# A transformer's expert router: raw gate scores, the attention mask added by TensorE, and a top-48 found in two halves

### Which function is being tuned?

```python
# latent attention: causal softmax over the 6 tokens of an image, per head
# expert layer, on x = layernorm(h):
xf = x.reshape(-1, d)                          # 384 x 256
k = int(bs * CAPACITY) // n                    # 384 / 8 = 48 tokens per expert
scores = (jnp.tanh(xf @ gate_w.T) + 1.0) * 0.5
vals, idx = jax.lax.top_k(scores.T, k)         # per expert, over all 384 tokens
y = _layernorm(xf[flat_idx], ln_gamma, ln_beta)
...                                            # two matmuls with a gelu between, per expert
out = xf.at[flat_idx].add(o * kept_w)
```

### Which lines change?

1. The gate is applied to the raw h: DVE subtracts each expert's mean weight from the gate (`gate_w`), which takes the place of subtracting a token's mean; the reciprocal root enters as the scale of the Tanh. For that `ternary_mean` gains two matmuls and `ternary_scale` two small operations. `turn_h` takes the place of `turn_x(3, g)` and waits for h alone. The gate's product now has tokens on partitions (96 x 8), so `turn_gate` turns the Tanh to rows.
2. The second normalisation is formed in closed form: POOL derives scale and shift from the first statistics (`shift_again`, five dependent operations per group), and `norm_again` moves from POOL to ACT. `norm(3, g)`, `twice_normed(g)` and `rs_tokens(4, g)` go.
3. The causal mask is written into PSUM by a PE matmul (`att_mask`), and the scores are accumulated onto it; `att_shift` keeps two DVE passes.
4. Orders on all engines change as shown.
5. The six rounds run on the two halves of the tokens side by side, one on partitions 0 to 7 and one on 32 to 39, each 192 long, without the last replace. The 48 best of one half are reversed, and the larger of each pair is kept; the least of these is the cut. PE turns the cut, DVE marks scores above and scores equal to the cut, and PE counts both in token order with four matmuls.

```diff
         def ternary_mean():
             mm(bank[0][:, 0:1], mean_m, w_abs, start=True, stop=True).then_inc(s("w_mean_done"), 1)
+            for k in range(KC):
+                i = mm(bank[0][:, E8:2 * E8], mean_m, lw["gate"][:, k, :], start=(k == 0), stop=(k == KC - 1))
+            i.then_inc(s("w_mean_done"), 1)
...
+        def att_mask(g):
+            pe.wait_ge(s("lt_dve"), 2 * g + 1)
+            mm(bank[4 * g][0:AR, 0:2 * GT].rearrange("q (i n) -> q i n", n=4 * T), ident[0:AR, 0:AR],
+               causal.unsqueeze(1).to_broadcast([AR, GI // 2, 4 * T]), start=True, stop=False, skip_group_check=True)
...
+        def turn_h(g):
+            pe.wait_ge(s(f"h_ready{g}"), 3)
...
         def gate_scores(g):
+            pe.wait_ge(s("w_chain"), 5)
             pe.wait_ge(s(f"xT_ready{g}"), 4)
-            for k in range(KC):
-                i = mm(bank[4 * g + 2][0:E8, 0:GT], lw["gate"][:, k, :], xT[:, g, k, :],
+            for u in range(TG):
+                for k in range(KC):
+                    i = mm(bank[4 * g + 2][0:TR, u * E8:(u + 1) * E8], xT[:, g, k, u * TR:(u + 1) * TR],
+                           gate_w[:, k, :], start=(k == 0), stop=(k == KC - 1))
...
         head_products(0)
-        keep_warm(7, 2)
         keep_warm(7, 1)
+        att_mask(0)
         att_scores(0)
...
         head_products(1)
+        keep_warm(0, 1)
+        att_mask(1)
+        att_scores(1)
         latent_out(0)
-        att_scores(1)
-        keep_warm(3, 5)
-        turn_x(3, 0)
-        keep_warm(3, 1)
-        gate_scores(0)
+        keep_warm(3, 3)
         spread_att(1, 0)
...
-        keep_warm(3, 3)
+        keep_warm(3, 2)
         latent_out(1)
-        keep_warm(3, 7)
-        turn_x(3, 1)
+        turn_h(0)
         keep_warm(3, 1)
+        turn_h(1)
+        gate_scores(0)
         gate_scores(1)
-        pe.wait_ge(s("halved"), G)
+        turn_gate(0)
+        keep_warm(3, 1)
+        turn_gate(1)
+        keep_warm(3, 1)
+        pe.wait_ge(s("halved"), 2 * G)
...
-        keep_warm(3, 15)
...
+        keep_warm(3, 9)
         pe.wait_ge(s("valT_ready"), 1)
-        pe.wait_ge(s("top"), 2 * TOP_ROUNDS + 1)
+        pe.wait_ge(s("top"), CUT_AT)
+        pe.transpose(bank[4][:, 0:E8], cut_row, ident[0:E8, 0:E8]).then_inc(s("cut_turned"), 1)
+        keep_warm(3, 1)
...
         def att_shift(g):
...
-            tt(flat_a, a4(bank[4 * g][0:AR, 0:2 * GT]),
-               causal.unsqueeze(1).to_broadcast([AR, GI // 2, 4 * T]), ALU.add).then_inc(s("att_chain"), 1)
-            dve.tensor_reduce(st(0, g), a3(0, g), AX.X, ALU.max).then_inc(s("att_chain"), 1)
-            tt(a3(1, g), a3(0, g), bc(st(0, g)), ALU.subtract).then_inc(s("att_chain"), 1)
...
+            dve.tensor_reduce(st(0, g), scored, AX.X, ALU.max).then_inc(s("att_chain"), 1)
+            tt(a3(1, g), scored, bc(st(0, g)), ALU.subtract).then_inc(s("att_chain"), 1)
...
         heads_out(1)
-        add_mixed(0)
         att_shift(1)
-        norm(3, 0)
         att_norm(1)
-        twice_normed(0)
         weigh(1, 0)
...
         sum_keys(1, 5)
+        add_mixed(0)
+        add_mixed(1)
         halve(0)
-        add_mixed(1)
-        norm(3, 1)
-        twice_normed(1)
+        halve_row(0)
         halve(1)
...
+        for n in range(TOP_ROUNDS):
...
+            dve.max(m8[:, n, :], src).then_inc(s("top"), 1)
+            if n == 0:
+                halve_row(1)
+            if n + 1 < TOP_ROUNDS:
...
+                dve.match_replace(work8[n % 2], m8[:, n, :], src, -1.0).then_inc(s("top"), 1)
...
+        dve.tensor_copy(m8_turned, best[1][:, ::-1]).then_inc(s("top"), 1)
+        tt(m8_turned, best[0], m8_turned, ALU.max).then_inc(s("top"), 1)
+        dve.tensor_reduce(cut8[:, 0:1], m8_turned, AX.X, ALU.min).then_inc(s("top"), 1)
+        dve.tensor_copy(cut_row, cut8[:, 0:1].to_broadcast([E8, P])).then_inc(s("top"), 1)
+        dve.wait_ge(s("valT_ready"), 1)
+        dve.wait_ge(s("cut_turned"), 1)
+        tt(maskT[:, 0], valT, cut, ALU.is_gt).then_inc(s("top"), 1)
+        tt(maskT[:, 1], valT, cut, ALU.is_equal).then_inc(s("top"), 1)
```

On ACT, and then on POOL (`shift_again` runs per group behind `rs_tokens(3, 0)` and `rs_tokens(3, 1)`):

```diff
         xT_out(3, 0)
+        xT_out(3, 1)
+        gate_out(0)
+        gate_out(1)
+        norm_again(0)
+        norm_again(1)
         with_norm(1, 0)
-        gate_out(0)
-        xT_out(3, 1)
-        gate_out(1)
         with_norm(1, 1)
         act.wait_ge(s("vals_turned"), 1)
         ac(valT, bank[5][:, 0:UT * E8].rearrange("p (t e) -> p t e", e=E8), ACT.Copy)\
             .then_inc(s("valT_ready"), 1)
...
+        def shift_again(g):
+            pool.tensor_tensor(t_sq[0:TR, sl], t_rs[0:TR, sl], t_rs[0:TR, sl], ALU.mult).then_inc(s("again"), 1)
...
+            pool.tensor_scalar(t_again[0:TR, sl], t_sq[0:TR, sl], -EPS, 1.0 + EPS, ALU.mult, ALU.add)\
+                .then_inc(s("again"), 1)
...
+            rsqrt(t_again[0:TR, sl], t_sq[0:TR, sl], "again", parts=TR)
...
+            pool.tensor_tensor(t_s2[0:TR, sl], t_rs[0:TR, sl], t_sq[0:TR, sl], ALU.mult).then_inc(s("again"), 1)
...
+            pool.tensor_tensor(t_d2[0:TR, sl], t_nm[0:TR, sl], t_s2[0:TR, sl], ALU.mult)\
+                .then_inc(s("again"), 1)
```

More of the change, by code:

```diff
@@ L249, in build @@
         o = U
-        val8 = carve(bench, o, TOK, parts=E8); o += TOK
-        work8 = [carve(bench, o + i * TOK, TOK, parts=E8) for i in range(2)]; o += 2 * TOK
-        sel8 = work8[1]
+        val8 = carve(bench, o, GT, parts=2 * QUAD)
+        work8 = [carve(bench, o + (i + 1) * GT, GT, parts=2 * QUAD) for i in range(2)]
+        cut_row = carve(bench, o + 3 * GT, P, parts=E8)
+        vals = carve(bench, o + 3 * GT + P, TOK, parts=E8); o += 3 * TOK
+        assert 3 * GT + P + TOK <= 3 * TOK
+        of_half = lambda v, g: v[QUAD * g:QUAD * g + E8]
         ow = U
@@ L934, in _ @@
+            pe.wait_ge(s("top"), CUT_AT + 3)
+            mm(order[:, :, 2, :], every[0:P, 0:P], sumT[:, 0:2, :], start=False, stop=False, skip_group_check=True)
+            pe.wait_ge(s("top"), CUT_AT + 4)
+            mm(order[:, 1, :, :], every[0:P, 0:P], sumT[:, 2, :].unsqueeze(1).to_broadcast([P, UT, E8]),
+               start=False, stop=True, skip_group_check=True).then_inc(s("ranked"), 1)
             pe.wait_ge(s("moved"), 16 * MOVES)
@@ L1249, in ternary_scale @@
                 ts(w_scale[:, 2:3], w_scale[:, 0:1], -0.5, None, ALU.mult).then_inc(s("w_chain"), 1)
+                ts(gate_mean, bank[0][:, E8:2 * E8], float(C), None, ALU.mult).then_inc(s("w_chain"), 1)
+                dve.wait_ge(s("w_chain"), 4)
+                tt(gate_w, lw["gate"], gate_mean.unsqueeze(1).to_broadcast([P, KC, E8]), ALU.subtract)\
+                    .then_inc(s("w_chain"), 1)
             def ternary_weight():
@@ new lines, in _ @@
+            best = [of_half(m8, g).rearrange("p r c -> p (r c)") for g in range(G)]
+            dve.wait_ge(s("top"), 2 * TOP_ROUNDS - 1)
+            dve.tensor_copy(m8_turned, best[1][:, ::-1]).then_inc(s("top"), 1)
+            dve.wait_ge(s("top"), 2 * TOP_ROUNDS)
+            tt(m8_turned, best[0], m8_turned, ALU.max).then_inc(s("top"), 1)
+            dve.wait_ge(s("top"), 2 * TOP_ROUNDS + 1)
+            dve.tensor_reduce(cut8[:, 0:1], m8_turned, AX.X, ALU.min).then_inc(s("top"), 1)
+            dve.wait_ge(s("top"), 2 * TOP_ROUNDS + 2)
@@ L1800, in gate_out, with norm_again @@
                 act.wait_ge(s("gate_done"), g + 1)
-                ac(work8[0][:, g * GT:(g + 1) * GT], bank[4 * g + 2][0:E8, 0:GT], ACT.Tanh)\
-                    .then_inc(s("gate_tanh2"), 1)
+                act.wait_ge(s(f"t_rs_ready{g}"), 4)
+                for u in range(TG):
+                    t = TG * g + u
+                    ac(gate_tok[0:TR, t, :], bank[4 * g + 2][0:TR, u * E8:(u + 1) * E8], ACT.Tanh,
+                       scale=t_rs[0:TR, t:t + 1]).then_inc(s("gate_tanh2"), 1)
+            def norm_again(g):
+                act.wait_ge(s("again"), 5 * (g + 1))
+                for t in range(TG * g, TG * (g + 1)):
+                    ac(xh2[0:TR, t, :], h[0:TR, t, :], ACT.Identity, bias=t_d2[0:TR, t:t + 1],
+                       scale=t_s2[0:TR, t:t + 1]).then_inc(s("xh2_ready"), 1)
             groups = range(G)
@@ L2028, in rs_and_shift @@
                     .then_inc(s("shift_ready"), 1)
-            def norm_again(g):
-                pool.wait_ge(s(f"t_rs_ready{g}"), 5)
-                for n in groups:
-                    pool.wait_ge(s(f"h_ready{n}"), 3)
-                for t in range(TG * g, TG * (g + 1)):
-                    pool.tensor_scalar(xh2[0:TR, t, :], xn[0:TR, t, :], t_mv[0:TR, t, 0:1], t_rs[0:TR, t:t + 1],
-                                       ALU.subtract, ALU.mult).then_inc(s("xh2_ready"), 1)
             def bias_base(g):
@@ L2190, in constants @@
         "mask": f(mask), "mask_cut": f(mask_cut), "causal": f(causal),
-        "slots": f(np.tile(np.arange(1, SW + 1), (P, 1))), "spread": f(spread), "heads8": f(heads8),
```

(1 more changed line is left out.)

118 lines of the change are left out of this document (63 added, 55 removed).

### What does the profiler show before the change?

One profiled execution on the slowest core, in us unless ns is written; L12 is line 12 of the kernel. 1 busy time (PEld: TensorE's weight loads), 2 busy tenths in 40 slices (PEclk: granted clock), 3 DMA queues, 4 the chain that ended last, 5 costly groups with the idle time before them and its releaser, 6 DMA issues.

```text
span 232.0 us, 3985 instructions
## 1 busy us (share of the span) xinstructions
PE 218.9 (94%) x1442; PEld 174.7 (75%) x1442; DVE 136.5 (59%) x424; ACT 71.2 (31%) x178; POOL 59.7 (26%) x118
## 2 busy tenths in 40 slices
PE   8999999999969999999999999999979899999995
PEld 6888888889958787779678877887758664655673
DVE  2697567576567565568567558668669525231212
ACT  2124232185667445214223320223030043130310
POOL 1044562366521132030241411221085140000000
PEclk9999999999999999999999999999999889999999
DMA  6999446930000000059999980000002205783002
GB/s 175 349 349 394 175 111 178 440 161 1 3 0 1 3 0 3 0 186 418 429 262 349 429 370 4 3 0 1 3 1 69 68 3 131 318 350 107 0 0 68
DMA packets 9747, 34.31 MB, mean 148 GB/s; under 512 B 1280, under 2 KB 3840, under 8 KB 7424
## 3 DMA queue, kind: packets, MB, share of 16 engines
q1 hardware_dynamic: 9728, 34.07, 40.8%
HBM read 32.88 MB, written 0.39 MB: 143 GB/s over the span
## 4 chain that ended last, share of the span: by engine, by line
PE 79%; DVE 14%; issue 3%; ACT 2%; POOL 1%; DVEq 0%; POOLq 0%
PE bank L442 18%; PE bank L999 6%; PE bank L973 6%; PE bank L664 5%; PE bank L566 4%; PE bank L673 4%; PE bank L544 3%; PE bank L591 3%; PE bank L431 3%; PE bank L941 3%; PE bank L725 2%; PE bank L736 2%; PE bank L454 2%; PE bank L1006 2%; PE bank L467 2%
## 5 line engine op out<-in xcount | busy, mean ns | idle before, releaser
L442 PE MATMUL bank<-desk,bench 118*126 118x256 f32 x190 | 43.7, 383 | 0.0
L442 PEld LDWEIGHTS bank<-desk,bench 118*126 118x126 f32 x190 | 35.5, 191 | 5.0
L431 PE MATMUL bank<-zeros 128*128 128x256 f32 x124 | 33.4, 405 | 1.1 <-POOL small L1932 1.1
L1937 POOL TENSOR_TENSOR small<-small 96x2 f32<-96x2 f32 (+2 forms) x15 | 9.9, 662 | 67.1 <-DVE small L1269 48.7
L431 PEld LDWEIGHTS bank<-zeros 128*128 128x128 f32 x124 | 23.1, 199 | 4.5 <-POOL small L1932 1.1
L1697 ACT ACTIVATE attic<-bank,cols 128x126 f32<-128x126 f32 x38 | 15.2, 452 | 14.0 <-PE bank L454 13.9
L1053 DVE TENSOR_REDUCE bench<-bench 118x70 f32<-118x630 f32 x19 | 14.7, 798 | 5.8 <-DMA bench<-patches 5.8
L1690 ACT ACTIVATE desk<-bank 126x256 f32<-126x256 f32 x19 | 7.3, 382 | 25.1 <-PE bank L442 21.9
L1945 POOL TENSOR_TENSOR small<-small 126x1 f32<-126x1 f32 x19 | 10.5, 565 | 16.3 <-DVE small L1059 11.4
L664 PE MATMUL bank<-bench,layw 128*128 128x192 f32 x72 | 13.1, 331 | 0.5 <-ACT bench L1753 0.4
L664 PEld LDWEIGHTS bank<-bench,layw 128*128 128x128 f32 x72 | 11.6, 190 | 1.5 <-ACT bench L1753 1.3
(11 more groups left out here) (197 smaller groups left out, 408.6 us busy)
## 6 DMA issues: line engine op xcount, KB each, us to landing
attic<-experts SPq DMA_DIRECT2D x10, 1024.0 KB, 8.7
desk<-experts SPq DMA_DIRECT2D x6, 1024.0 KB, 17.4
bench<-patches SPq DMA_DIRECT2D x19, 315.0 KB, 4.5
desk<-tokenizer_w SPq DMA_DIRECT2D x4, 576.0 KB, 5.8
layw<-layer_w SPq DMA_DIRECT2D x1, 2184.0 KB, 11.5
attic<-bias SPq DMA_DIRECT2D x8, 256.0 KB, 11.9
cons<-constants SPq DMA_DIRECT2D x1, 1258.0 KB, 5.6
desk<-conv_w SPq DMA_DIRECT2D x5, 128.0 KB, 3.4
```

What stands on the lines that cost most here:

```text
L431: mm(bank[b][:, 0:C], zeros[:, 0:P], zeros[:, :], start=True, stop=True)
L442: i = mm(conv_bank[t % 2][0:TP, 0:C], xt[t % XRING][0:KP, k, :], convw[0:KP, k, :], start=(k == 0), stop=(k == KX - 1))
L1937: pool.tensor_tensor(rs, var, half[0:parts, 0:rs.shape[1]], ALU.pow).then_inc(s(name), 1)
```

### What were the times without the change?

| | us |
|---|---|
| median of 3 runs (lowest, highest) | 234.01 (233.98, 235.32) |
| the profiled execution | 233.83 |
| its span, first to last instruction | 232.0 |
| mean granted TensorE clock in it | 0.991 of 2.4 GHz |

### What did the forecast say?

The prediction took a chain through PE, the latent attention's DVE passes and the rounds up to the picks as the bound. From 233.83 us, 0.44 - 1.6 - 1.5 + 0.15 = -2.5 gave 231.3, range 229.6 to 232.9.

### Did it help?

Faster: a run takes 1.3% less time than it did.

The changed kernel takes **231.61 us** (median of 20 runs, 229.09 to 234.00), the kernel before 233.82 (20 runs, 232.40 to 235.94). The ratio is 0.987, with a 95% interval of 0.984 to 0.990: faster by 1.3%, and 0.3 us from the forecast of 231.3. Ratios leave disturbed executions out on both sides, so that they need not be the quotient of the medians.

| mean granted clock | changed kernel, us (runs) | kernel before, us (runs beside the experiments) |
|---|---|---|
| 1.00 | 229.09 to 229.23 (3) | 232.27 to 233.19 (14) |
| 0.991 to 0.993 | none | 232.73 to 235.04 (25) |
| 0.984, 0.985 | 229.85 to 231.79 (10) | 233.99 to 236.45 (7) |
| 0.977, 0.978 | 232.29 to 233.28 (3) | 235.31 to 236.40 (4) |
| 0.971 | 233.47 to 234.00 (4) | none |

The account below looks back on a forecast made before the run.

Parts of the forecast that it names:

- Part 1: Column means of the gate, near 104 us: two more matmuls on PE, +0.44 us, ends 0 and +0.8.
- Part 2: Latent attention, mask by PE: one DVE pass less per group and group 1's scores earlier, -1.6 us in sum.
- Rival 4: Attention gain in group 1 stays hidden behind PE, 0.8 us less gained, or rounds do not shrink: 232.1, chance 0.13.
- Part 3: From group 1's add to the first pick: 13.55 us instead of 15.07, -1.5, `valT` 1.3 later than the cut.
- before each a gap of 0.15: POOL's second normalisation: a 0.15 us gap before each of five dependent operations, within 2.49 per group.
- Rival 1: Before the picks, the cut decides if POOL's dependent steps or ACT's queue are 1.3 us faster: 230.0, chance 0.15.
- the rounds do not shrink: Rounds of max and replace stay as long: cut 11.9 us after the add, 0.7 later than `valT`; 232.1.
- Part 4: TensorE clock before and in the gather: falls again, rank stage perhaps slow too, +0.15 us; gather keeps its old 1.7.
- rival 2: In the gather the clock does not fall, or rises early: 0.9 to 1.7 us less, about 230, chance 0.12.
- rival 3: At the gather the clock rises late, a low stretch longer than 3.45 us costs 0.9: 232.2, chance 0.18.
- rival 5: Clock low from the gather into the first expert's matmuls: 234.8 us with three stretches, 236.5 with four; chance 0.05.

Follow-up runs that it names:

- the gate-means run: Changed kernel with the gate's column means moved behind `states(0)` in place of one keep-warm, DVE's centering later: 230.53 us, ratio 0.982 to the kernel before.
- the long rounds: Changed kernel with the six rounds over all 384 tokens again, no halves: 235.16 us, 1.002 of before; with `valT` also copied early 234.09, 1.000.

### Why was the prediction right, and where it was not?

That the median was met within 0.3 us is luck: two errors of nearly one size stood against each other.

**Part 1**, +0.44: measured +0.51 (9.78 against 9.27 in the trace of before for the same stretch), and +0.5 by moving it away. Right; none of it was absorbed.

**Part 2**, -1.6: at full clock -1.61 (54.92 and 53.31, the gate-means run). Group 1 went from the first DVE pass behind its scores to the spread in 3.50, the number forecast, 0.88 less than the earlier trace rows had; group 0's saved pass and the earlier scores of group 1 make up the other 0.73 together, where 0.8 was taken (-0.5 and -0.3). The PSUM subtract took 553 ns, the SBUF one 554, so the errata section of the Trainium skill's page VectorE: DVE Perf Modes, by whose figures an estimated 0.065 more per operation was due, does not describe this case. Rival 4's wait for PE showed in two profiles with the clock low in group 1: 4.77 in place of 3.53.

**Part 3**, -1.5: measured 12.66 - 15.07 = -2.41. The mechanism was right in each step (round 0.83, first max 4.04 after the add, `valT` behind four activations, the turn of the cut behind `valT`, 2.27 from `valT` to the pick; the prediction's own terms for that add up to 2.48, not to the 2.3 that it writes). The term that was mis-sized is "before each a gap of 0.15". From one dependent POOL operation to the next the rows show 0.09 (172.65 + 0.19 to 172.93), and both groups together took from 172.28 to 177.07, 4.79 instead of 5.41. With ACT's part 0.1 shorter `valT` stood at 10.39 instead of 11.2, still 0.8 later than the cut (9.6). Rival 1 was met half way: 0.8 of the 1.3 that it asked of POOL and ACT. In rival 4 "the rounds do not shrink" was priced at 0.8; the long rounds, with nine keep-warms, cost 1.0 at equal clock, and about 3 in the medians.

**Part 4**, +0.15: this was the wrong step, by its size and by the place where it looked. "So the clock falls again, perhaps earlier" was right for the gather (181.95 to 185.30), but I looked for the clock there alone. By sums, parts 1 to 3 are 0.51 - 1.61 - 2.41 = -3.51, and the runs at full clock show 229.19 against 232.55, -3.36. The medians show -2.21. The difference of 1.15 is what the clock took back, where I had 0.15: over the runs it stood at 0.983 and not at 0.992. In the profile it fell at 97, 141 and 182 rather than at 183 alone, and at 141 a projection on the path took 3.52 instead of 1.97.

Part 3 was too small by 0.9, part 4 by 1.0; hence the forecast's 231.3 and the measured 231.61. Rivals 2 and 3 are not two worlds but two kinds of execution of one kernel: at 1.00 it takes 229.2 (rival 2 had 230), at 0.978 some 232.5 (rival 3 had 232.2), and the median lies between. For rival 3 and rival 5, nearest to the runs at 0.971 (233.5 to 234.0), only the numbers fit: the low stretch of the profiled gather was 3.35 us, not longer than the 3.45 before, and the others lay ahead of it.

That the keep-warms taken from the kernel before had held its clock up is shown: 0.991 fell to 0.963. The mask back on DVE points the same way, with the open end said there. Which edit of the change makes low stretches more frequent is not: more keep-warms ahead of group 0 and the projection back in its old place each left the clock between 0.983 and 0.989, and one low stretch of the profile lies ahead of every edit. With 6 to 20 runs each, steps of that size cannot be told apart.

### What carries over to other kernels?

Where the granted clock differs between executions, work out the sum at full clock and the clock's part apart: a forecast from one profile mixes them, and so does a median. Keep-warm work that an edit removes or replaces is priced by the clock that it holds, not by the time it takes; count PE's idle time ahead of each critical stage after the edit, over the whole edited stretch and not only where the old profile was slow. When one branch is shortened, look for the next ones before paying for more: here the cut was ready only 0.8 before `valT`, and with `valT` early the moves' DMA landed at about the time when the picks were ready.

### What the hardware did that I had not expected

- The clock fell right behind a stretch in which PE was busy for 3.00 of 3.00 us, with matmuls of 24 columns. Being busy did not hold it; in other executions the same matmuls were not followed by a fall.
- Cutting work on zeros cost 5.7 us (239.57 against 233.89), and moving the mask from PE back to DVE 4.4, where the DVE passes alone are worth 1.2.
- Keep-warms cut both ways: at the lower clock 18 passes took 5.77 us instead of 4.0 and held up the work behind them.
- MAX8 on 64 partitions of 192 elements takes 353 ns, like a DVE pass of 192 elements on 128 partitions (352), and 549 on 8 partitions of 384: no price for the partitions shows.
